# Four small tensors placed ahead of the weight buffer, which moves by 128 bytes

### Which function is being tuned?

```python
# x: (4, 512, 512); 16 heads of 128
x  = x + L0(x, cond)                       # block attention, projection, layer norm
x1 = ln(x) * (1 + scale1) + shift1
q, k, v = split(x1 @ qkv_w + qkv_b)        # 512 x 6144
attn = softmax(einsum('bthd,bshd->bhts', q, k) * 128 ** -0.5)
o  = einsum('bhts,bshd->bthd', attn, v)
y  = x + gate1 * (o @ out_w + out_b)       # 2048 x 512
x2 = ln(y) * (1 + scale2) + shift2
h  = gelu(x2 @ ffn_w1 + ffn_b1)            # 512 x 2048
x  = x + (y + gate2 * (h @ ffn_w2 + ffn_b2))
```

### What does the change do?

Four declarations of small tensors are moved from behind ada_cols and stats to a place ahead of W. Rounded up to 32 bytes each, they hold 128 bytes of a partition. W, raw, prob, wide, proj, ident, cols and ada_cols thereby lie 128 bytes higher. What is declared behind the four old places (xT, V, probT, O, xx_in, QK, rawT) lies where it lay, and so does acc, ahead of them.

```diff
         acc = sb("acc", [P, B * TT, D])
         neg_max = sb("neg_max", [P, TT])
         row_sum = sb("row_sum", [P, TT])
+        row_inv = sb("row_inv", [P, TT])
+        mean_var = sb("mean_var", [P, TT, 2])
+        rstd = sb("rstd", [P, TT])
+        minus_half = sb("minus_half", [P, TT])
         W = sb("W", [P, 4, 2, 4, 512], F32R)
         raw = sb("raw", [P, 4, 512])
         prob = sb("prob", [P, 2, TT * S])
...
         ada_cols = sb("ada_cols", [P, 4, KT, B])
-        row_inv = sb("row_inv", [P, TT])
         stats = sb("stats", [P, TT, 6])
-        mean_var = sb("mean_var", [P, TT, 2])
-        rstd = sb("rstd", [P, TT])
-        minus_half = sb("minus_half", [P, TT])
         sb("gap_before_x", [P, 4])
```

### What does the profiler show before the change?

How to read it: one execution, slowest core, us unless ns; L and a number is a source line. 1 busy time by engine, 2 the same in 40 slices (tenths; PEclk the granted TensorE clock), 3 DMA queues, 4 the chain that set the end, 5 groups by cost and what they waited for, 6 DMA issues and landing times.

```text
span 1551.8 us, 17898 instructions
## 1 busy us (share of the span) xinstructions
PE 1478.9 (95%) x6414; PEld 1187.0 (76%) x6414; DVE 883.8 (57%) x1573; ACT 572.4 (37%) x1166; POOL 777.5 (50%) x803
## 2 busy tenths in 40 slices
PE   4798899999999999999999999999999899999998
PEld 2276677778788888888888887887877788888887
DVE  5668677664554645546464454667756744333355
ACT  1045435453453634436354353534633221111110
POOL 2845738277663738748364873845655504122000
PEclk9899999999999999999999999999999999999999
DMA  9346766685845757666485585859377466323343
GB/s 325 135 143 159 230 183 161 182 259 162 241 124 152 187 146 209 189 191 171 128 204 157 155 252 152 207 143 244 99 248 223 160 226 230 108 92 126 109 129 102
DMA packets 217992, 273.31 MB, mean 176 GB/s; under 512 B 12320, under 2 KB 143456, under 8 KB 214824
## 3 DMA queue, kind: packets, MB, share of 16 engines
q1 hardware_dynamic: 181040, 205.05, 47.7%
q10 hardware_dynamic: 36864, 67.13, 12.9%
HBM read 175.60 MB, written 96.53 MB: 175 GB/s over the span
## 4 chain that ended last, share of the span: by engine, by line
PE 71%; DVE 12%; POOL 5%; ACT 5%; DMA 4%; issue 2%; ACTq 1%; SPq 0%; DVEq 0%; POOLq 0%
PE ps_m L1162 52%; PE ps_s L1162 17%; DMA rawT<-p_mid 4%; POOL probT L701 3%; ACT prob L846 2%; DVE stats L936 2%; DVE prob L1051 1%; ACTq L804 1%; DVE acc L963 1%; DVE QK L1000 1%; DVE raw L884 1%; DVE raw L960 1%; ACT probT L855 1%; POOL W L634 1%; ACT QK L796 1%
## 5 line engine op out<-in xcount | busy, mean ns | idle before, releaser
L701 POOL TENSOR_TENSOR probT<-rawT,probT 128x512 fp32r<-128x512 f32 x256 | 327.9, 1310 | 311.5 <-ACT probT L855 309.7
L1162 PE MATMUL ps_m<-xT,W 128*128 128x512 f32 x1536 | 360.6, 390 | 0.6 <-DVE xT L998 0.6
L1162 PEld LDWEIGHTS ps_m<-xT,W 128*128 128x128 f32 x1536 | 288.8, 188 | 62.1 <-DVE xT L998 2.3
L696 POOL TENSOR_SCALAR prob<-prob,row_inv 128x512 f32<-128x512 f32 x256 | 176.2, 705 | 84.8 <-DVE row_inv L1046 83.7
L1162 PE MATMUL ps_s<-QK 128*128 128x512 f32 x768 | 192.6, 397 | 15.1 <-DVE QK L1000 14.9
L1000 DVE SCALAR_TENSOR_TENSOR QK<-ps_m,cols,QK 128x512 fp32r<-128x512 f32 x128 | 94.5, 739 | 191.6 <-ACT QK L796 191.4
L846 ACT ACTIVATE prob<-ps_s,neg_max 128x512 f32<-128x512 f32 x256 | 172.6, 688 | 56.5 <-DVE neg_max L1041 56.5
L796 ACT ACTIVATE QK<-ps_m,cols 128x512 fp32r<-128x512 f32 x128 | 85.5, 689 | 284.2 <-PE ps_m L1162 230.6
L1162 PE MATMUL ps_m<-probT,V 128*128 128x512 f32 x768 | 185.9, 390 | 1.4 <-POOL probT L701 1.4
L1162 PEld LDWEIGHTS ps_s<-QK 128*128 128x128 f32 x768 | 143.5, 190 | 54.2 <-DVE QK L1000 25.2
L1162 PE MATMUL ps_m<-W,O 128*128 128x512 f32 x768 | 179.6, 392 | 4.3 <-DVE V L998 4.3
(11 more groups left out here) (135 smaller groups left out, 1329.7 us busy)
## 6 DMA issues: line engine op xcount, KB each, us to landing
p_mid<-prob SPq DMA_DIRECT2D x256, 256.0 KB, 4.8
rawT<-p_mid ACTq DMA_DIRECT2D x256, 256.0 KB, 5.4
xT<-xT_mid SPq DMA_DIRECT2D x96, 512.0 KB, 6.6
xT_mid<-xT SPq DMA_DIRECT2D x8, 2048.0 KB, 7.4
raw<-in_L_cond_qkv_w SPq DMA_DIRECT2D x12, 1024.0 KB, 6.0
raw<-in_L_cond_ffn_w SPq DMA_DIRECT2D x8, 1024.0 KB, 9.0
acc<-in_x SPq DMA_DIRECT2D x4, 1024.0 KB, 8.0
ada_raw<-in_L_cond_ada_w SPq DMA_DIRECT2D x4, 1024.0 KB, 10.5
```

Source lines behind the costliest of these rows:

```text
L696: nc.gpsimd.tensor_scalar(prob_tile(n, t), prob_tile(n, t), row_inv[:, t:t + 1], 1.0, ALU.mult, ALU.mult).then_inc(norm_done, 1)
L701: nc.gpsimd.tensor_tensor(probT[:, LO, j, :], rawT[:, j, :], f(probT[:, HI, j, :]), ALU.subtract).then_inc(c_lo, 1)
L1162: last = mm(out_ap, stationary(a, k), moving(c, k), start=(k == 0 and n == 0), stop=(k == last_k - 1 and n == len(PAIRS) - 1))
```

### What were the times without the change?

| | |
|---|---|
| time, median of 3 runs | 1556.91 us (1555.99 to 1561.11) |
| profiled execution, its own time | 1553.57 us |
| profiled execution, span from first to last instruction | 1551.8 us |
| mean granted TensorE clock | 0.987 |
| TensorE matmul busy | 1478.9 us, 95% of the span |
| VectorE / ScalarE / GpSimd busy | 883.8 / 572.4 / 777.5 us |
| mean HBM traffic | 175 GB/s |

### What did the forecast say?

The prediction took TensorE to set the end, busy for 95% of the span and 71% of the chain of waits. With the new distance priced at 0 us, it forecast 1556.9 us, the median of before, range 1549 to 1567.

### Did it help?

Change in run time: +1.4%.

The changed kernel took 1580.1 us (median of 4 runs, 1578.02 to 1581.39) beside 1556.45 us for the kernel before: a ratio of 1.0145 with a 95% interval of 1.0121 to 1.0169, or 23.7 us more. Its profiled execution took 1581.39 us, with a span of 1579.6 us, against 1553.57 and 1551.8 us before: 27.8 us more.

The account below looks back on a forecast made before the run.

Parts of the forecast that it names:

- the distance of the operands in 4,608 products: Products K, Q, V, Y, H and Z on TensorE: operand distance changes in 4,608 of 6,144, priced at 0 us.
- The sum: Whole kernel: 0 us of change, so 1556.9 us, the median of before.
- three pairs at the same speed: TensorE main loop: Q with K, probT with V, W with xT all take 226.7 ns per product, so distance costs nothing.
- 0 us at 0.67: Whole kernel: no change in time; 0.67 was the chance of staying within 0.3%.
- A surcharge on 4,608 products: Rival on TensorE: new distance makes a product's reads meet, about 62 us, ending at 1619 us; slower by over 0.3%: 0.20.
- a second 13.4 ns: Rival's price per TensorE product: 226.7 ns is 13.4 ns above 512 columns at 2.4 GHz (213.3 ns); as much again.

### Why was the prediction wrong?

**The main cause.** W moved by 128 bytes against every other tensor that it is multiplied with, and at that distance products on TensorE take longer: 48 products of W with another tensor took 11.20 us where they had taken 10.88, about 6.7 ns each on average. With 4,560 such products that is about 30 us, in line with the 32.2 us by which TensorE's busy time grew. Products with both operands in W, whose distance did not change, kept their pace at the new address: 5.44 us for 24, before and after. Run by themselves, with every other engine idle, series of 48 products took 10.88 to 10.92 us at distances that are whole multiples of 256 bytes, 11.00 us where the moving operand lay 64 bytes further, and 11.16 to 11.24 us at all others tried. Why the distance counts, that is, which reads get in each other's way, stays open. In the whole kernel, moving W's partners down by 128 bytes with W left alone cost the same (1580.4 us), and moving them down by 128 bytes in the changed kernel as well, to a distance 256 bytes short of the old one, gave everything back (1557.2 us).

**What was right.** The prediction said that TensorE sets the end and that what the change touches on that path is the distance of the operands in 4,608 products. In kind that held: no instruction changed and no other engine's busy time moved by more than 2 us. The count was 48 too high, as the products within W keep their distance. Products of Q with K, and of probT with V, whose operands moved by nothing against each other, kept 2.72 to 2.73 us for 12 in the groups read.

**The step that failed.** The sum had the price of the new distance at 0 us; 23.7 us came. The reason given for the 0 was the step that failed. "If the distance cost anything, one of them should differ": the prediction took three pairs at the same speed as evidence that distance is without effect. Q and K are 4,096 bytes apart, probT and V 16,384, xT and W were 97,536, which is no multiple of 2 KB but is 381 times 256. The other two are multiples of 256 as well. So all three pairs were at one and the same point of a pattern that repeats every 256 bytes, and the sample held no other. The prediction did note that 97,408 is an odd multiple of 128 that no row shows; it should have drawn from that that the rows were silent on the change, rather than forecast 0 us at 0.67.

**The rival.** A surcharge on 4,608 products was named as the strongest way to the other side, and that is what came. Its size was not: it was taken as a second 13.4 ns, the whole of what stands above 512 columns at 2.4 GHz, where 6.7 ns was measured, and so 62 us where TensorE's products took about 30 us more. No run shows that those 13.4 ns are a surcharge for reads that meet.

**Why 30 us of products made 23.7 us of time.** In the two profiled executions TensorE was busy for 32.2 us more. About 2 us of that is no larger than the scatter of its busy time: the kernel with W and its partners both moved, which runs at the old pace, had 1481.9 us beside the 1478.9 of before. TensorE's idle time fell by 4.4 us, 3.0 of it in waits for the low part of Q and K, which leaves the 27.8 us between those two executions. These waits were 14.9 and 16.4 us in the two kernels at the old pace, 11.9 and 13.2 us in the two slower kernels (the changed one, and the one with the partners alone moved). That a slower TensorE finds its operands ready sooner would explain it, but no run tests it. The medians differ by 23.7 us: the profiled execution of before was 2.9 us below its median, that of the changed kernel 1.3 us above.

**A page that bears on it.** The Trainium skill, on its page "SBUF — State Buffer", section "Who interferes with whom", says that TensorE never waits on anyone, and gives it two read ports that it calls independent, one for the moving operand and one for weight loads. The traces agree with the first: 48 products took 10.88 us alone, and the same in the kernel before, in a stretch of two such groups (21.8 us) in which VectorE was busy for 9.8, ScalarE for 6.7 and GpSimd for 6.5 us. But that the moving and the stationary operand can be placed without regard to each other does not follow, since with every other engine idle 48 products took 11.20 us instead of 10.88 by the distance between them. The measurement decides.

### What carries over to other kernels?

Where TensorE is the bottleneck and its products follow one another without a gap, declarations are part of the tuning: here four small tensors put ahead of a large buffer cost 1.5% by moving one operand against the other. For products of this shape with operands declared float32r, as here, keep the stationary and the moving operand a multiple of 256 bytes apart, pad the small tensors between them to a multiple of 256 bytes, and check by the starts of successive groups in the timeline that every pair runs at the same pace. A set of rows that all share a property (here, all multiples of 256) is no evidence on what happens without it.

### What did the runs show of the hardware?

- The pace of products depends on the distance of their operands in a partition. 48 products of 128x128 by 128x512 (float32, declared float32r) took 10.88 to 10.92 us at multiples of 256 bytes, 11.00 with the moving operand 64 or 320 bytes further, and 11.16 to 11.24 at the twelve other distances tried. The own address, moved by 64 or 128 bytes with the distance kept, made no more than 0.05 us.
- The loss is an average of unequal parts: 128 bytes off, products alone on TensorE start about 237 and 229 ns apart by turns, against 226 or 227 at distance 0.
- It needs no other engine, no transfer and no semaphore: the series were run with the other engines idle and about 1 GB/s of traffic, at a granted clock of 1.00.
- It isn't settled which reads meet: with a product's own pair apart and its neighbours' not, 48 products took 11.04 us, the other way round 10.97 us, both between 10.90 and 11.19; both series also alternate the addresses of each operand, so neither number belongs to one pair for certain.
